# Four engines' queues in another order, and two of twenty score blocks squared on GpSimd

## The chip, the cores and the metric

The kernel runs on all 8 cores of one Trainium2 chip. Each core works alone on half of the tokens of one batch row (with the other batch rows' attention repeated where a later stage needs it); no data passes between cores. The metric is the device time of the slowest core in microseconds (us). Five engines have instruction queues of their own and run them strictly in order: TensorE (PE), VectorE (DVE), ScalarE (ACT), GpSimd (POOL) and SyncE (SP, which starts the DMAs). They wait for each other by semaphores only.

## The reference, cut to what matters

Four sub-layers, each with a residual and a layer norm behind it:

```
x = layernorm(x + taylor_attention(x))    # 4 batches, 1024 tokens, 128 wide, 16 heads
x = layernorm(x + gated_recurrence(x))    # scan over the batch axis
x = layernorm(x + rwkv(x))                # 4 layers of time mixing and channel mixing
x = layernorm(x + sine_ffn(x))            # 128 -> 512 -> 128

# taylor_attention: the feature map is 1, x, x*x; with the causal mask,
#   weight(i, j) = (1 + (q_i . k_j) + (q_i . k_j)^2 / 2) and y_i = sum_j weight * v_j / sum_j weight
# rwkv, per layer:
#   h = layernorm(x); k, v, r = mix(h, shifted h) @ weights
#   wkv = running weighted mean (three scans over time: maximum, denominator, numerator)
#   x = x + (sigmoid(r) * wkv) @ Wo
#   h = layernorm(x); kk = relu(mix(h) @ Wk)^2; x = x + sigmoid(mix(h) @ Wr) * (kk @ Wv)
```

## The kernel before

**Attention** (`attention`). It runs 16 groups, 4 heads of one batch each. A group has 20 score blocks (`BLOCKS`), numbered m = 0 to 19: block m holds the scores of one tile of 128 keys against up to 512 queries, for two or four heads. Most blocks have 1024 elements per partition, four have 768 and two have 512. TensorE computes a block into one of three PSUM slots (`score`), ScalarE squares it from PSUM into SBUF (`square`), VectorE adds 1 and applies the causal mask to the 128-wide diagonal part of 12 of the 20 (`mask`), and TensorE multiplies squared blocks with the values into the PSUM tile `sums` (`add_step`). A slot is free once the block three places earlier has been squared. In the groups of the first three batches one more user comes between the blocks: the projection of a part of q or k for the next batch (`project`), which ScalarE rounds (`high`) and VectorE subtracts (`low`). The last group of each batch, `NORM_GROUP`, also has the attention's output product, its layer norm and transposes of the batch before it. VectorE has to divide finished sums too (`divide`, groups 1 and 2 of a batch), and to take the sums out of PSUM (`sums_out`). The order of the steps on TensorE and VectorE is a hand-written list, `group(g)`; ScalarE goes through m = 0 to 19 in turn; GpSimd does nothing in a group but one power of 8 numbers in a norm group.

**Recurrence** (`recurrence`). It is not touched.

**Mixing and feed-forward** (`mixing_and_feed_forward`). The time axis is cut in 4 chunks of 256 tokens. A round r is one chunk of one layer, 16 rounds in all. Every engine has a list `slot(s)` of steps, each with a lag: `at(s - 2, exp_old)` does step `exp_old` of round s-2 in slot s. So up to five rounds are in flight, and the list order is the queue order. Round r+4 (the same chunk in the next layer) needs `add_channel_mix` of round r. The path of one round is: statistics, power on GpSimd, normalise (`tm_normalise`), turn on TensorE, copy, products for k, v, r, `running_maximum`, the three arguments on GpSimd (`old_argument`, `new_argument`, `lead_argument`), exponentials on ScalarE, `weigh_new` and `weigh_lead` on GpSimd (exponential times v), scans `denominator` and `numerator` on VectorE, logs, `divide`, `output`, `add_time_mix`, a second norm (`cm_normalise`), turn, `copy_ch`, `share_of_ch`, `cmix_k`, `c_keys`, relu and square, `c_values`, `gated_values`, `add_channel_mix`. In the last layer only the last two chunks (c = 0 and 1 in `ff` steps) go the whole way and on into the feed-forward part, whose sine waves need another ScalarE table (loaded in `phase_waves`).

## Time and profile before

| | us |
|---|---|
| median of 3 runs | 592.77 |
| lowest, highest | 591.93, 602.1 |
| profiled execution | 592.62 |
| its span on the slowest core (core 2) | 590.8 |
| spans of the 8 cores | 583.6 to 590.8 |

The stages of core 2: setup and projections to 35 us, attention groups from there to about 345, recurrence to about 400, the 16 rounds from 400 to 567, and the rest of the feed-forward part to 590.8. The busy time of an engine is the sum of its instructions' spans; the instructions of VectorE and ScalarE overlap at their ends by about 0.1 us, so the start of one to the start of the next is what an instruction costs.

### The profile page before, as it was taken

Reading aid. Unit: us, or ns where it says so; the run is one execution under the profiler, and the core shown is the slowest. Engines: PE = TensorE matmul, PEld = TensorE weight load, DVE = VectorE, ACT = ScalarE, POOL = GpSimd, SP = SyncE. Lnnn points to the kernel's source line nnn. Section 1 sums busy time; section 2 is a strip of 40 time slices with the busy share of each in tenths; the row PEclk is TensorE's granted clock in tenths of the full one; section 3 lists DMA queues with packets and bytes.
Section 4 is the critical chain, followed back from the end, with each engine's and each line's share of the span. In section 5 each row is a group of like instructions: output and inputs, shape, how many; then the busy total and the mean of one; then the engine's idle time right before and its main releaser. Section 6 shows DMA issues by size and latency. Waiting matters only on the chain. (4 is left out here: it accounts for less than half of the span.)

```text
span 590.8 us, 10568 instructions; the slowest of 8 cores (583.6 to 590.8 us)
## 1 busy us (share of the span) xinstructions
PE 517.6 (88%) x3500; PEld 277.5 (47%) x3500; DVE 383.7 (65%) x989; ACT 458.2 (78%) x780; POOL 123.6 (21%) x168
## 2 busy tenths in 40 slices
PE   3756999999999999999999998994889898995765
PEld 1622333333334333343333444453678787874554
DVE  2512344544677447675476739648899999987666
ACT  1454899999998999989999862953589898885554
POOL 9000000000001000010000101104556565646243
PEclk9957899999999999999999998997799999998988
DMA  7999968989786978977784129000000000000000
GB/s 187 224 134 244 192 155 163 158 125 180 157 165 96 180 161 181 174 118 160 109 150 75 19 39 250 13 0 1 1 2 1 2 1 2 2 1 1 1 2 18
DMA packets 22263, 56.75 MB, mean 96 GB/s; under 512 B 6209, under 2 KB 8642, under 8 KB 21954
## 3 DMA queue, kind: packets, MB, share of 16 engines
q1 hardware_dynamic: 22178, 56.03, 48.6%
q8 instruction: 28, 0.46, 0.4%
q14 instruction: 25, 0.20, 0.2%
q10 hardware_dynamic: 32, 0.07, 0.1%
HBM read 34.84 MB, written 17.04 MB: 88 GB/s over the span
## 5 line engine op out<-in xcount | busy, mean ns | idle before, releaser
L512 ACT ACTIVATE att_probs<-att_slot 128x1024 f32<-128x1024 f32 (+2 forms) x320 | 269.5, 997 | 23.9 <-PE att_slot L420 17.6
L620 DVE SCALAR_TENSOR_TENSOR att_probs<-att_probs,att_causal 128x256 f32<-128x256 f32 x192 | 96.2, 512 | 110.7 <-ACT att_probs L512 109.3
L450 PE MATMUL att_sums<-att_probs,att_v_strips 128*32 128x512 f32 (+3 forms) x1536 | 160.0, 505 | 0.9 <-issue 0.6
L420 PE MATMUL att_slot<-att_q_rows,att_k_rows 49*128 49x512 f32 (+3 forms) x768 | 131.3, 411 | 16.5 <-DMA att_k_rows<-parts 8.2
L420 PEld LDWEIGHTS att_slot<-att_q_rows,att_k_rows 49*128 49x128 f32 x768 | 64.0, 191 | 142.2 <-ACT att_probs L512 109.1
L121 POOL TENSOR_TENSOR rec_rstd<-rec_var_eps,rec_neg_half 128x8 f32<-128x8 f32 (+1 forms) x8 | 10.3, 1291 | 345.7 <-DVE rec_var_eps L114 345.7
L450 PEld LDWEIGHTS att_sums<-att_probs,att_v_strips 128*32 128x32 f32 x1536 | 33.9, 109 | 51.3 <-issue 43.6
L497 ACT ACTIVATE att_hi<-att_slot 128x1024 fp32r<-128x1024 f32 x16 | 16.4, 1024 | 24.4 <-PE att_slot L376 15.1
L1314 PE MATMUL mix_ring<-mix_c_xk,mix_from_ck 128*128 128x256 f32 x112 | 27.9, 392 | 8.0 <-DVE mix_c_xk L1633 8.0
L533 DVE SCALAR_TENSOR_TENSOR att_lo<-att_slot,att_hi 128x1024 fp32r<-128x1024 f32 x16 | 19.6, 1224 | 19.8 <-ACT att_hi L497 19.8
L594 DVE TENSOR_TENSOR y_strips<-att_sums,att_before 128x512 f32<-128x512 f32 x32 | 21.9, 686 | 12.2 <-PE att_sums L450 12.2
L1331 PE MATMUL mix_ring<-mix_from_cv,mix_relu 128*128 128x128 f32 x224 | 27.5, 276 | 2.5 <-ACT mix_relu L1476 2.4
L1331 PEld LDWEIGHTS mix_ring<-mix_from_cv,mix_relu 128*128 128x128 f32 x224 | 27.0, 192 | 4.0 <-ACT mix_relu L1476 3.4
L1314 PEld LDWEIGHTS mix_ring<-mix_c_xk,mix_from_ck 128*128 128x128 f32 x112 | 20.1, 189 | 12.9 <-DVE mix_c_xk L1633 10.7
L376 PE MATMUL att_slot<-den,att_wq 128*128 128x512 f32 x32 | 17.4, 671 | 9.5 <-DMA att_wk<-in_wkT 9.4
L612 DVE RECIPROCAL att_weight<-den 128x128 f32<-128x128 f32 x24 | 22.7, 944 | 0.0
L1476 ACT ACTIVATE mix_relu<-mix_relu 128x256 f32<-128x256 f32 x56 | 21.8, 419 | 0.4
L1472 ACT ACTIVATE mix_relu<-mix_ring 128x256 f32<-128x256 f32 x56 | 19.6, 375 | 3.0 <-PE mix_ring L1314 3.0
L1599 DVE TENSOR_SCALAR mix_cm_xn<-stream,mix_cm_moments,mix_cm_rstd 128x128 f32<-128x128 f32 x30 | 18.6, 658 | 2.0 <-POOL mix_cm_rstd L1886 1.1
L1898 POOL TENSOR_TENSOR mix_e_old<-mix_top 128x256 f32<-128x256 f32 x16 | 11.1, 695 | 30.3 <-DVE mix_top L1655 30.3
L1926 POOL TENSOR_TENSOR mix_top_sum<-mix_num,mix_lead_v 128x256 f32<-128x256 f32 x15 | 12.4, 824 | 19.5 <-DVE mix_num L1675 19.5
L376 PE MATMUL att_slot<-den,att_wk 128*128 128x512 f32 x32 | 15.7, 612 | 0.1
(251 smaller groups left out, 825.4 us busy)
## 6 DMA issues: line engine op xcount, KB each, us to landing
att_q_rows<-parts SPq DMA_DIRECT2D x96, 128.0 KB, 4.4
att_k_rows<-parts SPq DMA_DIRECT2D x96, 128.0 KB, 7.2
parts<-att_hi SPq DMA_DIRECT2D x16, 512.0 KB, 3.8
parts<-att_lo SPq DMA_DIRECT2D x16, 512.0 KB, 4.6
den<-in_xT SPq DMA_DIRECT2D x4, 512.0 KB, 8.4
rec_x_in_tok<-in_x SPq DMA_DIRECT2D x4, 512.0 KB, 5.8
num<-y_strips SPq DMA_DIRECT2D x63, 32.0 KB
den<-y_strips SPq DMA_DIRECT2D x63, 32.0 KB
```

The source lines that it names most:

```text
L376: mm = nc.tensor.matmul(out[:, a], (wk if k else wq)[:, unit * P:(unit + 1) * P], x_T[:, b * T + a.start:b * T + a.stop], start=True, stop ...
L420: mm = nc.tensor.matmul(slot[:, to:to + queries.stop - queries.start], k_rows[gi % 2][rows, h, keys], q_rows[gi % 2][rows, h, queries], st ...
L450: mm = nc.tensor.matmul(sums[STRIP * h:STRIP * h + STRIP, from_:to], v_strips[:, j, HPG * gi + h, :], probs[i % RING][:, h, from_ - lo_:to ...
L512: nc.scalar.activation(probs_of(m), scores_of(g, m), ACT.Square).then_inc(squared, 1)
L533: nc.vector.scalar_tensor_tensor(lo[n % STAGES][:, :], source[:, :], 1.0 if n % 2 else SCALE, hi[n % STAGES][:, :].bitcast(F32), ALU.mult, ...
L594: nc.vector.tensor_tensor(y_strips[:, gi % 2, halves[a]].rearrange("p (n t) -> p n t", t=P), sums[:, halves[a]].rearrange("p (n t) -> p n ...
L612: nc.vector.reciprocal(weight[:, :], tile_n(den)).then_inc(weight_done, 1)
L620: nc.vector.scalar_tensor_tensor(diag, diag, 1.0, causal[:, None, :].to_broadcast([P, n_heads_of(m), P]), ALU.add, ALU.mult).then_inc(prob ...
L1314: nc.tensor.matmul(bank_of(r, "c_keys", f), w_ck[:, of_layer(r, FFN, f)], of(c_xk, r), start=True, stop=True).then_inc(kk_ready[f], 1)
L1331: mm = nc.tensor.matmul(bank_of(r, "c_values")[:, cols(t)], of(relu[f], r)[:, cols(t)], w_cv[:, of_layer(r, FC * C, f)], start=(f == 0), s ...
L1472: nc.scalar.activation(of(relu[f], r), bank_of(r, "c_keys", f), ACT.Relu).then_inc(relu_done[f], 1)
L1476: nc.scalar.activation(of(relu[f], r), of(relu[f], r), ACT.Square).then_inc(squared[f], 1)
```

## The change

1. In the 12 plain groups (all but the last group of each batch) blocks 10 and 15 are copied from PSUM to SBUF by VectorE (`copy_scores`) and squared there by GpSimd; the PSUM slot is free after the copy. ScalarE no longer squares them.
2. Plain groups get new hand-written lists on TensorE, ScalarE and VectorE; the norm groups keep the old one, without `divide` and `take_own`. The projection moves from behind block 9 to behind block 7.
3. The lists `slot(s)` of all four engines in the mixing stage are permuted, with other lags.
4. The sine table is loaded one slot earlier on ScalarE.

The core of it (the long lists are shown by their effect below):

```diff
+        SHARED = lambda g: () if g % GROUPS == NORM_GROUP else (10, 15)
+        squared_to = lambda g, m: N_BLOCKS * g + m + 1 - shared_to(g, m)
-        PARTS_AT, OUT_AT, TURN_AT = 9, 1, 18
+        PARTS_AT, OUT_AT, TURN_AT = lambda g: 9 if g % GROUPS == NORM_GROUP else 7, 1, 18
...
+            def copy_scores(g, m):
+                dve.wait_ge(scores_ready, N_BLOCKS * g + m + 1)
+                buffer_free(dve, g, BLOCKS[m][0])
+                nc.vector.tensor_copy(probs_of(m), scores_of(g, m)).then_inc(copied, 1)
...
+                for m in SHARED(g):
+                    pool.wait_ge(copied, shared_to(g, m))
+                    nc.gpsimd.tensor_tensor(probs_of(m), probs_of(m), probs_of(m), ALU.mult).then_inc(pool_squared, 1)
...
+                ff(s - 6, copy_x3_T)
+                ff(s - 9, activation_of, 3)
+                if s == FIRST_FF + 6:
+                    phase_waves(nc, act, keep["ff"])
```

**VectorE in a plain group.** Before, from the low part of the projection to the end of a plain group (masks are `att_probs<-att_probs,att_causal`, the two instructions of a division are `att_weight` and `num`):

```order
L533 SCALAR_TENSOR_TENSOR att_lo<-att_slot,att_hi 128x1024
L620 SCALAR_TENSOR_TENSOR att_probs<-att_probs,att_causal 128x4x128
L574 COPY att_v_strips<-num 128x8x4x8
L620 SCALAR_TENSOR_TENSOR att_probs<-att_probs,att_causal 128x2x128
L612 RECIPROCAL att_weight<-den 128x128
L614 TENSOR_TENSOR num<-num,att_weight 128x128
```

Now, in the same place:

```order
L646 SCALAR_TENSOR_TENSOR att_lo<-att_slot,att_hi 128x1024
L738 SCALAR_TENSOR_TENSOR att_probs<-att_probs,att_causal 128x2x128 x2
L732 COPY att_probs<-att_slot 128x4x256
L138 TENSOR_SCALAR stream<-den,rec_own 128x1024
L738 SCALAR_TENSOR_TENSOR att_probs<-att_probs,att_causal 128x4x128 x2
L732 COPY att_probs<-att_slot 128x4x128
L738 SCALAR_TENSOR_TENSOR att_probs<-att_probs,att_causal 128x2x128 x2
```

The low part now comes ahead of the masks of blocks 5 and 6, and the copy of block 10 ahead of the masks of blocks 9 and 10; the mask of block 10 (the second of the pair) waits for GpSimd, and the copy of block 15 stands behind it.

**VectorE in a round of the mixing stage.** Before, from the second norm to the gate:

```order
L1599 TENSOR_SCALAR mix_cm_xn<-stream,mix_cm_moments,mix_cm_rstd 128x128 x2
L1667 SCALAR_TENSOR_TENSOR mix_den<-mix_e_old,mix_den,mix_e_new 128x256
L1675 SCALAR_TENSOR_TENSOR mix_num<-mix_e_old,mix_num,mix_e_new_v 128x256
L1681 TENSOR_TENSOR mix_bottom<-mix_den,mix_lead 128x256
L1701 TENSOR_TENSOR mix_product<-mix_ring,mix_e_cr 128x256
L1633 SCALAR_TENSOR_TENSOR mix_c_xk<-mix_ch,mix_from_c_before_share,mix_c_share 128x256
L1686 TENSOR_TENSOR mix_bottom<-mix_bottom,mix_e_r 128x256
```

Now:

```order
L1745 TENSOR_SCALAR mix_cm_xn<-stream,mix_cm_moments,mix_cm_rstd 128x128 x2
L1815 SCALAR_TENSOR_TENSOR mix_den<-mix_e_old,mix_den,mix_e_new 128x256
L1829 TENSOR_TENSOR mix_bottom<-mix_den,mix_lead 128x256
L1823 SCALAR_TENSOR_TENSOR mix_num<-mix_e_old,mix_num,mix_e_new_v 128x256
L1781 SCALAR_TENSOR_TENSOR mix_c_xk<-mix_ch,mix_from_c_before_share,mix_c_share 128x256
L1849 TENSOR_TENSOR mix_product<-mix_ring,mix_e_cr 128x256
L1834 TENSOR_TENSOR mix_bottom<-mix_bottom,mix_e_r 128x256
```

`cmix_k` (writes `mix_c_xk`) moved ahead of `gated_values` (writes `mix_product`), and the sum of denominator and lead ahead of the numerator.

**ScalarE in a round.** Before, from the exponentials to the copy of h:

```order
L1434 ACTIVATE mix_e_old<-mix_e_old,mix_from_vectors 128x256
L1438 ACTIVATE mix_e_new<-mix_e_new 128x256
L1421 COPY mix_v<-mix_ring 128x256
L1442 ACTIVATE mix_lead<-mix_lead 128x256
L1480 ACTIVATE mix_e_cr<-mix_e_cr 128x256
L1425 ACTIVATE mix_e_r<-mix_e_r 128x256
L1484 ACTIVATE mix_e_cr<-mix_e_cr,mix_one 128x256
```

Now:

```order
L1580 ACTIVATE mix_e_old<-mix_e_old,mix_from_vectors 128x256
L1626 ACTIVATE mix_e_cr<-mix_e_cr 128x256
L1588 ACTIVATE mix_lead<-mix_lead 128x256
L1584 ACTIVATE mix_e_new<-mix_e_new 128x256
L1630 ACTIVATE mix_e_cr<-mix_e_cr,mix_one 128x256
L1567 COPY mix_v<-mix_ring 128x256
L1634 ACTIVATE mix_e_cr<-mix_e_cr 128x256
```

The copy of v, for which GpSimd's `weigh_new` waits, moved from third to sixth place, and the three steps of the channel gate (`mix_e_cr`) to ahead of the copy of ch. TensorE's products keep their cyclic order from round to round but for the order of the four `c_keys`; only the slot's boundary moved.

## Rows read from the trace of the kernel before

**Rows 1.** The page: busy time of each engine, share of the span, instructions.

```profile
PE 517.6 (88%) x3500; PEld 277.5 (47%) x3500; DVE 383.7 (65%) x989; ACT 458.2 (78%) x780; POOL 123.6 (21%) x168
```

**Rows 2.** Windows: busy time of each engine, clock, DMA share, GB/s.

```profile
145.00:166.00 21.00, 20.82 (x162) 7.79 (x158) 15.02 (x28) 20.24 (x24) 0.00 (x0) 1.00 0.86 149
480.00:500.00 20.00, 17.82 (x113) 15.60 (x111) 18.58 (x58) 17.71 (x51) 12.01 (x17) 1.00 0.01 1
```

**Rows 3.** Waits in 60 to 340 us: total us, times, longest.

```profile
PEld att_slot L420 <- ACT att_probs L512: 101.2, 162, 1.6
```

**Rows 4.** Timeline of ScalarE: start, duration, instruction; a plain group, then groups without projection.

```profile
147.84 1.02 ACT L497 ACTIVATE att_hi<-att_slot 128x1024 fp32r<-128x1024 f32 x1 [0.24 <-PE att_slot L376]
149.38 16.73 ACT L512 ACTIVATE att_probs<-att_slot 128x1024 f32<-128x1024 f32 x20 [0.52 <-PE att_sums L450]
...
289.75 36.24 ACT L512 ACTIVATE att_probs<-att_slot 128x1024 f32<-128x1024 f32 x43
```

**Rows 5.** Timeline of TensorE in a plain group.

```profile
164.34 1.98 PE L376 MATMUL att_slot<-den,att_wq 128*128 128x512 f32 x4
166.25 0.50 PE L420 MATMUL att_slot<-att_q_rows,att_k_rows 49*128 49x256 f32 x4
...
168.11 1.07 PE L450 MATMUL att_sums<-att_probs,att_v_strips 128*32 128x384 f32 x16
169.11 0.68 PE L420 MATMUL att_slot<-att_q_rows,att_k_rows 49*128 49x512 f32 x4
169.72 1.06 PE L450 MATMUL att_sums<-att_probs,att_v_strips 128*32 128x512 f32 x8
170.72 0.62 PE L420 MATMUL att_slot<-att_q_rows,att_k_rows 49*128 49x384 f32 x6
```

**Rows 6.** Groups of instructions by form: total us, mean ns, idle before.

```profile
L620 DVE SCALAR_TENSOR_TENSOR att_probs<-att_probs,att_causal 128x512 f32<-128x512 f32 x64 | 44.3, 692 | 47.5 <-ACT att_probs L512 46.6
L533 DVE SCALAR_TENSOR_TENSOR att_lo<-att_slot,att_hi 128x1024 fp32r<-128x1024 f32 x16 | 19.6, 1224 | 19.8 <-ACT att_hi L497 19.8
L1926 POOL TENSOR_TENSOR mix_top_sum<-mix_num,mix_lead_v 128x256 f32<-128x256 f32 x15 | 12.4, 824 | 19.5 <-DVE mix_num L1675 19.5
L1022 POOL TENSOR_TENSOR mix_from_shares<-mix_from_vectors 128x4 f32<-128x4 f32 x4 | 0.8, 203 | 31.3 <-DMA mix_from_cv<-in_cm_vT 31.3
```

**Rows 7.** Timeline of a round of the mixing stage, all engines.

```profile
467.06 0.60 DVE L1599 TENSOR_SCALAR mix_tm_xn<-stream,mix_tm_moments,mix_tm_rstd 128x128 f32<-128x128 f32 x2
467.66 0.73 POOL L1914 TENSOR_TENSOR mix_e_new_v<-mix_e_new,mix_v 128x256 f32<-128x256 f32 x1
467.73 1.42 DVE L1599 TENSOR_SCALAR mix_cm_xn<-stream,mix_cm_moments,mix_cm_rstd 128x128 f32<-128x128 f32 x2
...
471.02 0.39 PE L1322 MATMUL mix_ring<-mix_from_cr_before,mix_ch 128*128 128x128 f32 x2
472.24 1.99 PE L1314 MATMUL mix_ring<-mix_c_xk,mix_from_ck 128*128 128x256 f32 x8 [0.83 <-DVE mix_c_xk L1633]
```

**Rows 8.** Timeline of VectorE: the running maximum of two rounds, nine apart.

```profile
435.75 0.75 DVE L1655 TENSOR_TENSOR_SCAN mix_top<-mix_from_vectors,mix_top,mix_k 128x256 f32<-128x256 f32 x1
...
519.02 0.74 DVE L1655 TENSOR_TENSOR_SCAN mix_top<-mix_from_vectors,mix_top,mix_k 128x256 f32<-128x256 f32 x1
```

**Rows 9.** Timeline of a late round: the scans beside GpSimd.

```profile
531.31 0.75 DVE L1667 TENSOR_TENSOR_SCAN mix_den<-mix_e_old,mix_den,mix_e_new 128x256 f32<-128x256 f32 x1
531.58 1.00 POOL L1914 TENSOR_TENSOR mix_e_new_v<-mix_e_new,mix_v 128x256 f32<-128x256 f32 x1 [0.83 <-ACT mix_v L1421]
532.54 0.72 POOL L1920 TENSOR_TENSOR mix_lead_v<-mix_lead,mix_v 128x256 f32<-128x256 f32 x1
532.67 1.14 DVE L1675 TENSOR_TENSOR_SCAN mix_num<-mix_e_old,mix_num,mix_e_new_v 128x256 f32<-128x256 f32 x1 [0.62 <-issue]
```

**Rows 10.** The chain that ended last, in order of time: start, us, what.

```profile
560.30 0.49 DVE mix_c_xk L1633
...
574.22 1.28 ACT L750
```

More of the change, by code:

```diff
@@ L263, in jobs_after, with jobs_of @@
                 yield ("out" if m == OUT_AT else "turn", b - 1)
+        def jobs_of(g, kind):
+            return [which for m in range(N_BLOCKS) for k, which in jobs_after(g, m) if k == kind]
         USERS = []
@@ L446, in add_step @@
                 else:
-                    pe.wait_ge(squared, squared_to(g, last))
+                    for m in range(last + 1):
+                        if BLOCKS[m][0:2] == (i, a) and (m == last or (m in SHARED(g)) != (last in SHARED(g))):
+                            wait_squared(pe, g, m)
                 from_, to = from_of(i, a), halves[a].stop
@@ new lines, in copy_turned, with group @@
+            def copy_turned(g):
+                for which in jobs_of(g, "turn"):
+                    copy_x1_T(nc, act, keep, which, slot_of("turn", which))
+            def group(g):
+                at(g, square, 0)
+                at(g, square, 1)
+                at(g, square, 2)
+                at(g, square, 3)
+                at(g, square, 4)
+                at(g, square, 5)
+                at(g, square, 6)
+                at(g, square, 7)
+                at(g, high_next)
+                at(g, square, 8)
+                at(g, square, 9)
+                at(g, square, 11)
+                at(g, square, 12)
+                at(g, square, 13)
+                at(g, square, 14)
+                at(g, square, 16)
+                at(g, square, 17)
+                at(g, square, 18)
+                at(g, square, 19)
@@ L525, in _ @@
+            for g in range(N_GROUPS):
+                if g % GROUPS == NORM_GROUP:
+                    norm_group(g)
+                else:
+                    group(g)
         @block.vector
@@ L623, in split_low @@
             def split_low(g):
-                for kind, which in jobs_after(g, PARTS_AT):
-                    low(which, slot_of(kind, which))
+                for which in jobs_of(g, "parts"):
+                    low(which, slot_of("parts", which))
             def own_step(g):
@@ L1836, in slot @@
[L1836 to L1846 removed]
+                at(s - 1, tm_normalise)
@@ new lines, in slot @@
+                mixed_at(s - 3, cm_normalise)
+                ff(s - 5, fs_statistics)
+                at(s - 2, denominator)
+                ff(s - 8, add_wave, 1)
+                ff(s - 8, add_wave, 2)
+                ff(s - 5, fs_aggregate)
+                if s == 1:
+                    finish_sum(nc, dve, keep, 2)
+                mixed_at(s - 2, add_denominator)
+                if s == 1:
+                    finish_rows(nc, dve, keep, 1)
+                at(s - 2, numerator)
+                whole(s - 3, cmix_k)
@@ L1872, in slot @@
                 if s != 1:
                     at(s, tm_statistics)
-            for s in range(ROUNDS + 11):
+                ff(s - 14, normalise_last)
+                whole(s - 3, cap_cr)
+                ff(s - 4, fx_add_eps)
+                ff(s - 10, fo_statistics)
+                if s != 1:
+                    at(s, tm_aggregate)
+                ff(s - 4, centre)
+                ff(s - 8, add_wave, 3)
+                ff(s - 7, add_wave, 0)
+                ff(s - 5, normalise_x3)
@@ L1876, in _ @@
+                if s == 0:
+                    negate_decay()
+                mixed_at(s - 2, add_time_mix)
+                ff(s - 6, round_off, 0)
+            for s in range(ROUNDS + 14):
                 slot(s)
```

352 lines of the change are left out of this document (211 added, 141 removed).

## The prediction

> **What bounds the kernel now.** I read the page first, then the windows, the waits, and timelines of one attention group and one mixing round. The page's shares [rows 1] mix stages with different limits, so they settle nothing by themselves.
>
> In the attention groups TensorE's spans cover nearly everything (20.82 of 21 us) and ScalarE's 20.24 [rows 2]. The waits tell them apart: TensorE's weight loads wait for ScalarE's squares 162 times, 101.2 us in all [rows 3]. ScalarE never waits in a group but around the projection: 0.24, then 1.02 for the rounding, then 0.52, then 20 squares back to back in 16.73 [rows 4]. These four make 18.5 us, the period of a group with a projection. In groups without one 43 squares stand in one unbroken piece of 36.24 us [rows 4], 0.84 each, so such a group lasts 16.6 to 16.9. ScalarE is the bound there.
>
> TensorE is not far behind. A 512-wide step of the weighted sums costs 1.00 from its start to the next instruction, one of 384 and one of 128 together 1.00, two 512-wide score pairs 0.61, the projection 1.91 [rows 5]. A group has sum steps of 6 x 512, 2 x 384, 2 x 256 and 2 x 128 columns, so 6.0 + 2.0 + about 1.1 = 9.1, and 24 score pairs, 12 of them 512 wide (12 x 0.30) and 4 each of 384, 256 and 128 (about 0.28, 0.22, 0.15), so 6.2. Sum: 15.3, with the projection 17.2 to 17.3. ScalarE's lead over TensorE as a bound is thus 1.2 to 1.3 us a group, and no change of ScalarE's work can bring more.
>
> In the mixing stage VectorE is busy 18.58 of 20 us, TensorE 17.82 and ScalarE 17.71 [rows 2]. Nine rounds take 519.02 - 435.75 = 83.3 us, 9.25 each [rows 8]. VectorE's own list, each step at its duration less the 0.1 overlap, comes to 7.6 without waits. Two things lengthen it. The second norm's two `mix_cm_xn` take 1.42 together while the same form for `mix_tm_xn` takes 0.60; beside the slow ones runs GpSimd's `mix_e_new_v` [rows 7]. And `mix_c_xk` stands behind `mix_product`, so TensorE, done with the receptance about 471.24, starts `c_keys` at 472.24 [rows 7]. That is 1.0 us of a TensorE round whose products alone need about 8.0 (9.25 less this wait and some 0.3 at the turn).
>
> **The change part by part.**
>
> *Attention: what ScalarE loses.* Blocks 10 (1024 elements) and 15 (512) at 0.84 a mean block [rows 4] are about 0.9 and 0.5: 1.4 us a group. ScalarE would need 17.1 with a projection and 15.2 without. TensorE becomes the bound at 17.3 and 15.3.
>
> *Attention: what it adds.* Two VectorE copies from PSUM. No such copy is in the trace; the nearest row is the low part, 1024 elements, 1.22 [rows 6], so 1.2 for block 10 and 0.65 for block 15 by half of it. VectorE has 15.0 busy of 21 us in the fuller window [rows 2], 13 of a group's 18.5; 1.9 more fits, though with little room in the six groups that also divide. GpSimd was idle there (0.00 of 21 us) [rows 2]. Its product of two tensors takes 0.20 for 4 elements and 0.82 for 256 at the slowest [rows 6], 0.73 in [rows 7]. A straight line through 0.20 and 0.73 gives 2.3 for 1024 and 1.3 for 512. Four times 0.82 is 3.3, the upper end. The lower end is 2.0, the same line less the spread of such rows. I take 2.3, since the fixed part is seen in a row.
>
> *Attention: where the new wait ends.* Sum step (4,0) needs the mask of block 10. From score 10 the chain is: score 0.3 and its landing 0.2, copy 1.2, the mask of block 9 ahead in the queue 0.69 [rows 6], GpSimd 2.3, mask 0.69, hand-overs 0.2: 5.6 us. TensorE has seven score blocks from 10 to 17 (six or seven pairs and a double one, 2.2) and sum steps of 128, 512, 384 and 256 columns (2.5) to do first, 4.7 to 5.0. So it waits 0.6 to 0.9 there once a group, less what the neighbouring waits for ScalarE would have cost anyway. Copy 15 is held behind the same mask, so block 18 comes just as late and no later. I take 0.6: a period of 17.9 and, without a projection, 16.0. Gain 0.6 a group. Groups 1, 2, 4, 5, 6, 8, 9 and 10 have a projection, 12, 13 and 14 none; group 0 starts under DMA loads and counts nothing; norm groups keep their list. 11 x 0.6 = **6.6 us**. The ends: at 3.3 us for the square the wait grows by 1.0, and 11 x -0.4 is a loss of 4.4; with no wait at all 8 x 1.2 + 3 x 1.3 = 13.5.
>
> *The lock.* Rows show that VectorE and GpSimd hold each other up: `mix_cm_xn` as above, and in a late round `mix_e_new_v` took 1.00 instead of 0.73 when it began inside the denominator scan, and the numerator scan 1.14 instead of 0.74 inside `mix_lead_v` [rows 7, 9]. The Trainium skill, SBUF — State Buffer, section "SBUF: two separate sides", says that VectorE and GpSimd share a port pair under an exclusive lock, and that a VectorE instruction with two SBUF inputs takes part in it against a GpSimd one that reads SBUF. By that rule every mask (two SBUF inputs) would stand still for as long as a GpSimd square runs; the trace agrees for the scans. In the chain above the only masks in that stretch are those that I already put in series, so the sum stays; what it would do to a fuller VectorE is the second rival.
>
> *Rounds.* The copy of v moves behind three other ScalarE steps, so `weigh_new` starts later. `mix_cm_xn` should run free, which gives VectorE 0.8 a round. But `weigh_new` and `weigh_lead` then fall on the scans, as in [rows 9], where the denominator and numerator took 533.81 - 531.31 = 2.5 us instead of 1.4. So some 1.0 comes back, less 0.1 to 0.3 that the sum of denominator and lead now covers. What stays is the order of `cmix_k`: it no longer waits behind `gated_values`, and the four smaller VectorE waits (0.7 a round, 9.25 less 7.6 less the 0.8) mostly go. VectorE's round is 7.6 + 1.0 + 0.15 = 8.75. TensorE at 8.0 plus about 0.4 for the copy of h between the turn and the keys is 8.4, below it. Gain 9.25 - 8.8 = 0.45 a round. The first two rounds and the last two are bound by the latency of one chunk, so 12 rounds: **5.4 us**. The ends: the collisions cost more than before, 0; TensorE's 8.4 is reached, 12 x 0.85 = 10.
>
> *The end.* The chain has the table load of 1.28 (`ACT L750`) ahead of the second chunk's hidden products, and the second-chunk `mix_c_xk` at 560.30 [rows 10]. The load moves into the time when ScalarE waits for the first chunk's hidden products: -1.3. `mix_c_xk` moves ahead of `mix_product`: -0.7. **2.0 us**; ends 0 and 3.
>
> *Nothing for the rest.* The DMAs keep their order; a group's rows are fetched a whole group ahead, at 0.86 of the DMA time now [rows 2], 0.89 at the shorter period.
>
> Sum: 592.6 - 6.6 - 5.4 - 2.0 = **578.6**, against the profiled execution's own 592.62, which is 0.15 below the median of 592.77.
>
> **The rivals.**
>
> *Both floors are reached (0.2).* No wait for mask 10, and the rounds at TensorE's 8.4. For it: ScalarE's 0.76 us around the projection may shrink, and the new order puts four sum steps between score 10 and its use. Against it: VectorE is the fullest engine of the mixing stage. 592.6 - 12 (of the 13.5) - 9 - 2 = 569.6.
>
> *The lock eats the gain (0.27).* Masks wait for whole squares, and in the groups that divide VectorE has 13 + 1.9 plus 2.3 and 0.6 of standing still, 17.8, as much as TensorE. Then the period stays near 18.3 and the scans give back what the norm gained. Attention 2, rounds 2, end 2: 586.6.
>
> *Slower (0.08).* One mechanism: GpSimd's square of block 10 takes twice my line, 4.6 us, since both of its inputs and the masks want the same reads. Every plain group then waits 2.3 us more before sum step (4,0): 11 x (2.3 - 0.6) = 18.7 lost, against 7.4 gained elsewhere: 592.6 + 18.7 - 7.4 = 603.9. It decides from where the attention loses 7.4, 0.67 a group, which is a square of 2.3 + 0.6 + 0.67 = 3.6 us. Slowest row scaled by four: 3.3. Hence unlikely.
>
> **How the numbers follow.** My forecast has 0.45. About 2% (12 us, so 580.8) is what a measurement of this kernel can tell from no change. Of the forecast's 0.45 some 0.3 lies below 580.8; the first rival is all below; the second above it, within 2%; the last mostly above 604. Faster 0.53, same 0.41, slower 0.06. Two in ten left out: the range goes from the middle of the first rival, lowered a little for the bound of 10 us in the rounds, 566, to 591 above the second.
>
> **What would show it.** ScalarE's squares at 18 in a plain group and gaps between them; the rounded part's spacing (18.5 before) at about 17.9, in the last batch 16.0; GpSimd's 24 new products at 2.3 and 1.3; TensorE waiting for VectorE's mask once a group; `mix_cm_xn` at 0.34; the numerator scan above 1.0; the wait ahead of `c_keys` below 0.3; running maxima 8.8 apart; no table load in the last chain. The forecast is wrong if the squares on GpSimd take over 3.3 us, if the masks' mean duration rises, or if the rounds stay at 9.2.

## The result: 1.3% faster, half of what was forecast

The changed kernel takes 586.7 us (median of 19 runs, 582.7 to 596.2) where the kernel before takes 593.3 on the same chips. The ratio is 0.9874, with a 95% interval of 0.9848 to 0.9899: faster by 7.5 us, beyond doubt, but within 2%. (In some runs the cores of one die, four of the eight, have a lower clock and take longer; ratios and the medians over cores leave such runs out, the medians of a kernel's runs do not.) The forecast was 578.6 us, in a range of 566 to 591.

The page's first row, to be held against [rows 1]:

```profile
PE 512.9 (88%) x3500; PEld 276.9 (47%) x3500; DVE 417.4 (71%) x1013; ACT 442.2 (76%) x756; POOL 173.5 (30%) x192
```

ScalarE lost 16 us of work, VectorE gained 34, although the 24 copies account for only 22.9 of that: the other 11 us are, on balance, VectorE's old steps taking longer. Where they do so decided this case.

A table by stage shows it best. Each number is the median over the eight cores of one profiled execution, worked out from the start of the first score block of each group and from the start of each `running_maximum`. "First" are the two intervals from the 1st maximum to the 3rd, "nine" those from the 3rd to the 12th, "last" those from the 12th to the 15th, "end" what follows.

| kernel | groups 1-10 | group 11 | groups 12-14 | to 1st maximum | first | nine | last | end |
|---|---|---|---|---|---|---|---|---|
| before | 187.81 | 21.31 | 49.78 | 84.1 | 18.94 | 84.06 | 25.41 | 55.24 |
| changed | 181.81 | 21.09 | 49.96 | 83.0 | 17.55 | 84.81 | 25.60 | 53.68 |
| attention's part alone | 181.79 | 21.09 | 49.95 | 82.5 | 18.85 | 83.47 | 25.41 | 55.27 |
| mixing's part alone | 187.89 | 21.31 | 49.78 | 84.8 | 17.50 | 84.82 | 25.60 | 53.21 |
| own_step later | 181.15 | 21.08 | 48.74 | 83.9 | 17.63 | 84.81 | 25.60 | 53.87 |
| tm_add_eps later | 181.82 | 21.09 | 49.96 | 83.7 | 17.70 | 82.49 | 25.57 | 52.80 |
| both moves | 181.15 | 21.08 | 48.75 | 84.6 | 17.62 | 82.49 | 25.57 | 53.17 |

The columns of groups, "nine" and "last" repeat within 0.1 us on nearly every core; "first" spreads over up to 0.6 us, and "end" over 0.4 to 2.7. The fourth column says nothing about the change: in nearly every kernel some cores take 82.3 to 83.3 there and others 83.8 to 85.0. Without it the stages give -6.0 - 0.2 + 0.2 - 1.4 + 0.75 + 0.2 - 1.6 = -8.1 us, and the median core indeed went from 587.3 to 578.8. The slowest core, which is what counts, went from 591.0 to 584.5 only.

**Attention after.** Waits in 60 to 340 us of core 2 (total us, times, longest), to be held against [rows 3]:

```profile
PEld att_slot L435 <- ACT att_probs L576: 68.7, 105, 0.8
...
DVE att_probs L738 <- POOL att_probs L841: 16.1, 9, 1.8
...
PEld att_sums L473 <- DVE att_probs L738: 11.8, 41, 1.5
```

TensorE's weight loads wait for ScalarE a third less, and the matmuls themselves no longer do: a plain group with a projection takes 17.64 us (18.51 before) and TensorE has no gap over 0.08 us in it. The timeline of VectorE, GpSimd and TensorE in such a group (start, duration, instruction) holds the new chain:

```profile
163.59 1.23 DVE L732 COPY att_probs<-att_slot 128x1024 f32<-128x1024 f32 x1
...
164.74 0.68 DVE L738 SCALAR_TENSOR_TENSOR att_probs<-att_probs,att_causal 128x512 f32<-128x512 f32 x1
164.90 2.27 POOL L841 TENSOR_TENSOR att_probs<-att_probs 128x1024 f32<-128x1024 f32 x1 [12.82 <-DVE att_probs L732]
...
167.20 0.69 DVE L738 SCALAR_TENSOR_TENSOR att_probs<-att_probs,att_causal 128x512 f32<-128x512 f32 x1 [1.79 <-POOL att_probs L841]
...
168.17 0.64 PE L473 MATMUL att_sums<-att_probs,att_v_strips 128*32 128x256 f32 x8
```

Copy and square cost what was expected (1.23 and 2.27 us). But the mask of block 9, which the prediction put in series, begins ahead of the square and ends beside it, in its usual 0.68. So the mask of block 10 is done at 167.89, and sum step (4,0) starts 0.28 later without a gap.

Group 12 is different. The same view on core 5, the slowest:

```profile
275.27 1.22 DVE L732 COPY att_probs<-att_slot 128x1024 f32<-128x1024 f32 x1 [1.55 <-PE att_slot L435]
...
276.41 1.27 DVE L141 SCALAR_TENSOR_TENSOR stream<-den,rec_own,stream 128x1024 f32<-128x1024 f32 x1
276.57 2.87 POOL L841 TENSOR_TENSOR att_probs<-att_probs 128x1024 f32<-128x1024 f32 x1 [19.18 <-DVE att_probs L732]
...
277.61 2.98 DVE L738 SCALAR_TENSOR_TENSOR att_probs<-att_probs,att_causal 128x512 f32<-128x512 f32 x2
...
280.04 1.08 PE L473 MATMUL att_sums<-att_probs,att_v_strips 128*32 128x256 f32 x8 [1.15 <-DVE att_probs L738]
```

In groups 8 and 12 `own_step` (L138 in group 8, 0.74 us, and L141 in group 12, 1.27 us) stands between the copy and the mask of block 9. The square has begun by then, and the two masks take 2.98 us instead of 1.37: the first, begun at 277.61, ends only 0.55 us after GpSimd is done at 279.44. TensorE waits 1.15 us. (In group 8 the same mask takes 2.38 us and TensorE waits 0.59.) The group takes 17.6 us on seven cores where it took 16.52 before. On core 5 it took 20.14; the windows of that core (PE, PEld, DVE, ACT, POOL busy, granted clock, DMA share, GB/s) show why:

```profile
276.00:278.00 2.00, 2.00 (x24) 0.46 (x12) 2.00 (x3) 2.00 (x3) 1.43 (x1) 1.00 0.52 80
278.00:280.00 2.00, 0.89 (x10) 0.41 (x6) 2.00 (x2) 1.87 (x3) 1.44 (x1) 1.00 0.24 41
280.00:282.00 2.00, 1.96 (x14) 0.68 (x18) 2.00 (x4) 0.11 (x1) 0.73 (x1) 0.52 0.00 0
282.00:284.00 2.00, 2.00 (x16) 0.57 (x12) 1.30 (x2) 1.29 (x2) 0.42 (x1) 0.50 0.00 0
284.00:286.00 2.00, 2.00 (x12) 0.34 (x10) 1.03 (x3) 1.56 (x2) 0.00 (x0) 0.50 0.46 127
```

TensorE had been busy at the upper level, waited, and was then granted half (0.50 to 0.52, the 1.2 GHz level) for nearly 7 us. One more place where masks meet GpSimd costs nothing: in six of the twelve plain groups (0, 1, 2, 4, 8 and 12) a 128x256 mask meets the square of block 15 and takes 1.26 us instead of 0.42; groups 1 and 2 are no longer for it than groups 5 and 6, whose masks keep their time.

**The rounds after.** Windows of core 5, to be held against the second of [rows 2]:

```profile
480.00:500.00 20.00, 18.51 (x114) 15.81 (x113) 19.73 (x61) 15.99 (x49) 13.48 (x18) 1.00 0.01 2
```

VectorE is busy 19.73 of 20 us, against 18.58. A round now takes 9.42 us every time; before it took 9.34 on average over the same nine, one of which lasted 9.94. (The prediction's 9.25 is over nine other rounds, from the 4th maximum to the 13th [rows 8]; the table begins with the 3rd.) The timeline of VectorE and GpSimd in one round of core 0:

```profile
469.79 0.76 DVE L1815 TENSOR_TENSOR_SCAN mix_den<-mix_e_old,mix_den,mix_e_new 128x256 f32<-128x256 f32 x1
470.07 0.99 POOL L2066 TENSOR_TENSOR mix_e_new_v<-mix_e_new,mix_v 128x256 f32<-128x256 f32 x1 [0.92 <-ACT mix_v L1567]
470.58 0.76 DVE L1829 TENSOR_TENSOR mix_bottom<-mix_den,mix_lead 128x256 f32<-128x256 f32 x1
471.03 0.91 POOL L2072 TENSOR_TENSOR mix_lead_v<-mix_lead,mix_v 128x256 f32<-128x256 f32 x1
471.27 1.21 DVE L1823 TENSOR_TENSOR_SCAN mix_num<-mix_e_old,mix_num,mix_e_new_v 128x256 f32<-128x256 f32 x1
472.40 0.45 DVE L1781 SCALAR_TENSOR_TENSOR mix_c_xk<-mix_ch,mix_from_c_before_share,mix_c_share 128x256 f32<-128x256 f32 x1
472.56 0.88 POOL L2078 TENSOR_TENSOR mix_top_sum<-mix_num,mix_lead_v 128x256 f32<-128x256 f32 x1 [0.63 <-DVE mix_num L1823]
...
473.11 0.61 DVE L1834 TENSOR_TENSOR mix_bottom<-mix_bottom,mix_e_r 128x256 f32<-128x256 f32 x1
...
476.16 0.64 POOL L2055 TENSOR_TENSOR mix_e_new<-mix_k,mix_top 128x256 f32<-128x256 f32 x1
476.19 0.64 DVE L1739 TENSOR_SCALAR mix_tm_var_eps<-mix_tm_moments 128x2 f32<-128x2 f32 x1
...
478.70 0.60 DVE L1745 TENSOR_SCALAR mix_cm_xn<-stream,mix_cm_moments,mix_cm_rstd 128x128 f32<-128x128 f32 x2
```

`cm_xn` is free of GpSimd, as forecast: 0.60 for two instead of 1.42 [rows 7]. But four other steps now meet it: the numerator 1.21 instead of 0.72, the sum of denominator and lead 0.76 instead of 0.39, the second `mix_bottom` 0.61 instead of 0.42, and `tm_var_eps`, which handles two numbers per partition, 0.64 instead of 0.15. Together +1.54 us, against 0.82 saved. The rest of the balance is the waits: VectorE was idle 0.66 us a round before and is idle 0.13 now.

**The end.** ScalarE's timeline on core 0: the table load now stands behind the first chunk's copy and 2.4 us ahead of the second chunk's.

```profile
562.15 1.28 ACT L896 ACT_TABLE_LOAD   x1
...
565.87 0.37 ACT L1638 COPY mix_x_T<-mix_ring 128x256 f32<-128x256 f32 x1 [0.24 <-PE mix_ring L1485]
```

### The profile page after: what moved, and what is told of

Same layout as the page of the kernel before. It is cut to its first block and busy times, and to the rows that moved or that the text cites. A ratio compares the mean times of both kernels' runs of the same rounds, so it can differ in the third digit from the quotient of the medians.

```text
span 584.9 us, 10593 instructions; the slowest of 8 cores (572.7 to 584.9 us)
## 1 busy us (share of the span) xinstructions
PE 512.9 (88%) x3500; PEld 276.9 (47%) x3500; DVE 417.4 (71%) x1013; ACT 442.2 (76%) x756; POOL 173.5 (30%) x192
## 5 line engine op out<-in xcount | busy, mean ns | idle before, releaser
L576 ACT ACTIVATE att_probs<-att_slot 128x1024 f32<-128x1024 f32 (+2 forms) x296 | 258.0, 972 | 28.4 <-PE att_slot L435 25.1
L473 PE MATMUL att_sums<-att_probs,att_v_strips 128*32 128x512 f32 (+3 forms) x1536 | 156.9, 504 | 2.3 <-DVE att_probs L738 1.7
L738 DVE SCALAR_TENSOR_TENSOR att_probs<-att_probs,att_causal 128x256 f32<-128x256 f32 x192 | 101.5, 552 | 64.5 <-ACT att_probs L576 45.8
L435 PE MATMUL att_slot<-att_q_rows,att_k_rows 49*128 49x512 f32 (+3 forms) x768 | 124.0, 406 | 17.1 <-DMA att_k_rows<-parts 8.5
L435 PEld LDWEIGHTS att_slot<-att_q_rows,att_k_rows 49*128 49x128 f32 x768 | 61.8, 190 | 130.3 <-ACT att_probs L576 72.1
L841 POOL TENSOR_TENSOR att_probs<-att_probs 128x1024 f32<-128x1024 f32 (+1 forms) x24 | 41.6, 1735 | 234.9 <-DVE att_probs L732 234.9
L391 PE MATMUL att_slot<-den,att_wq 128*128 128x512 f32 x32 | 19.3, 734 | 9.6 <-DMA att_wk<-in_wkT 9.3
L732 DVE COPY att_probs<-att_slot 128x1024 f32<-128x1024 f32 (+1 forms) x24 | 22.9, 953 | 3.7 <-PE att_slot L435 3.6
L1460 PEld LDWEIGHTS mix_ring<-mix_c_xk,mix_from_ck 128*128 128x128 f32 x112 | 20.1, 189 | 4.9 <-DVE mix_c_xk L1781 2.2
L1454 PE MATMUL mix_ring<-mix_from_o,mix_gated 128*128 128x128 f32 x60 | 11.6, 321 | 8.7 <-DVE mix_gated L1840 8.7
L1823 DVE TENSOR_TENSOR_SCAN mix_num<-mix_e_old,mix_num,mix_e_new_v 128x256 f32<-128x256 f32 x16 | 18.6, 1163 | 0.9 <-POOL mix_e_new_v L2066 0.7
```

What stands on the lines that cost most here:

```text
L435: mm = nc.tensor.matmul(slot[:, to:to + queries.stop - queries.start], k_rows[gi % 2][rows, h, keys], q_rows[gi % 2][rows, h, queries], st ...
L473: mm = nc.tensor.matmul(sums[STRIP * h:STRIP * h + STRIP, from_:to], v_strips[:, j, HPG * gi + h, :], probs[i % RING][:, h, from_ - lo_:to ...
L576: nc.scalar.activation(probs_of(m), scores_of(g, m), ACT.Square).then_inc(squared, 1)
L732: nc.vector.tensor_copy(probs_of(m), scores_of(g, m)).then_inc(copied, 1)
L738: nc.vector.scalar_tensor_tensor(diag, diag, 1.0, causal[:, None, :].to_broadcast([P, n_heads_of(m), P]), ALU.add, ALU.mult).then_inc(prob ...
L841: nc.gpsimd.tensor_tensor(probs_of(m), probs_of(m), probs_of(m), ALU.mult).then_inc(pool_squared, 1)
```

## The experiments

Ratios are to the kernel before, on the same chip, with 95% intervals. Stage times are medians over the eight cores of one profiled execution, as in the table.

### The two parts apart

First kernel: everything up to the recurrence from the changed kernel, the rest from the kernel before. Second: the reverse.

> The attention part of the change alone; the recurrence, the mixing rounds and the feed-forward part are those of the kernel before. If the two parts add up, the attention gives all that the stage table of the changed kernel shows for it: groups 1 to 10 shorter by 6.0 us together (17.64 instead of 18.51 in a plain group), groups 12 to 14 longer by 0.2 (49.95 instead of 49.78), and rounds of 9.25 as before: about -6 on the median core, and on the slowest core -4 to -6. Rival: the gain at the entry of the mixing stage (1.1 us from the last group to the first maximum) also belongs to the attention's order; then -7 on the median core. If the wait behind group 12's square starts the lower clock by itself, some cores show group 12 at 20 instead of 17.6 here too.

> The mixing and feed-forward part of the change alone, with the attention of the kernel before. If the rounds are bound by VectorE's list with what GpSimd adds to it, a steady round takes 9.42 us as in the changed kernel (9.25 to 9.35 before), the first two rounds gain 1.4 and the end 1.5: -2 us in all, too little for a clear verdict. Rival: the rounds are slower in the changed kernel because TensorE's clock or the attention's end leaves them in another state; then they would take 9.25 or less here and the gain would be 3 to 4 us.

Measured: 0.9907 (0.9883 to 0.9931) and 0.9961 (0.9940 to 0.9982), so -5.5 and -2.3 us; their sum, -7.8, is the whole change's -7.5. The attention's part gives the whole 6.0 us of groups 1 to 10 and takes nothing back in the rounds; with the old mixing lists behind it the nine rounds are even 0.6 shorter (83.47), which the whole change does not show, and why was not looked into. The rounds of 9.42 come from the mixing lists alone, so the second rival fell; what that part brings lies in its first two rounds (-1.4) and in the end (-2.0). The first rival stays open: its 1.1 us lie in the column that scatters by more than that, and the median core of the first kernel gained 6.6 us, between the 6 and the 7 of the two forecasts.

### What the sharing brings, and what the order

```diff
- SHARED = lambda g: () if g % GROUPS == NORM_GROUP else (10, 15)
+ SHARED = lambda g: ()                                         # first kernel: ScalarE squares all
+ SHARED = lambda g: () if g % GROUPS == NORM_GROUP else (10,)  # second: block 15 back on ScalarE
```

The squares go back into ScalarE's list in their places, and the copies leave VectorE's.

> The changed kernel with its new lists, but ScalarE squares all 20 blocks of a plain group (no copy, nothing on GpSimd). If the squares taken from ScalarE are what shortens the groups, a plain group with a projection goes back to 18.5 and one without to 16.7 (20 squares at 0.84 and 1.7 around the projection), and groups 1 to 10 take 187 to 188 instead of 181.8. Rival: the new order, with the projection behind block 7, alone takes the pauses around the projection away; then a group with a projection is at 17.7 to 18.0 without any sharing, and groups 12 to 14 take 49.8.

Measured: 0.9973 (0.9945 to 1.0002); plain groups at 18.31 with a projection and 16.87 without (16.63 before), groups 1 to 10 at 185.91, groups 12 to 14 at 50.61. ScalarE on core 2, by timeline:

```profile
145.07 14.90 ACT L576 ACTIVATE att_probs<-att_slot 128x1024 f32<-128x1024 f32 x18
160.42 1.03 ACT L561 ACTIVATE att_hi<-att_slot 128x1024 fp32r<-128x1024 f32 x1 [0.46 <-PE att_slot L391]
161.34 9.54 ACT L576 ACTIVATE att_probs<-att_slot 128x1024 f32<-128x1024 f32 x11
```

One pause of 0.46 is left of the two of 0.24 and 0.52 in [rows 4]. So the order is worth 0.2 us a plain group with a projection and costs 0.2 without one; the sharing is worth 0.7 in both. Group 11, a norm group, takes 21.09 here too, so its 0.2 also comes from the lists. Neither rival of this run came whole: the order alone gives part of the gain, the sharing most of it.

> The changed kernel with block 10 alone on GpSimd; ScalarE squares block 15 again (0.5 us). TensorE showed no gap in a plain group of the changed kernel, so it sets 17.64 there, and ScalarE had about 18.5 - 1.4 = 17.1 to do: with block 15 back it is at 17.6. I expect 17.64 to 17.8 with a projection and 16.2 to 16.4 without: block 15 brings nothing or little, and half of the GpSimd work would do. Rival: ScalarE is still the bound of the changed kernel's groups; then they grow by 0.5, to 18.1.

Measured (one run): 17.64 and 16.17, groups 1 to 10 at 181.81, the same as with both blocks. With 0.5 us more work ScalarE changes nothing, so not ScalarE but TensorE is the bound of the changed kernel's plain groups, at 17.64 and 16.17, and block 15's trip through VectorE and GpSimd brings nothing.

### own_step out of GpSimd's way

```diff
                 at(g, copy_scores, 10)
-                at(g, own_step)
                 at(g, mask, 9)
...
                 at(g, mask, 15)
+                at(g, own_step)
```

> The changed kernel with one step of VectorE's plain list moved: own_step (it adds 1.27 us in groups 8 and 12 only) stands behind the mask of block 15 instead of ahead of the mask of block 9. Theory: own_step pushes the mask of block 9 into GpSimd's square of block 10, where it takes 2.3 us instead of 0.68, and TensorE waits 1.15 for it in group 12 and 0.59 in group 8. Then group 12 falls from 17.6 to 16.2 and group 8 from 18.5 to 17.8, -2.0 us on every core, and no core shows group 12 at the lower clock (20.1 us on the slowest core of the changed kernel's profile), so the slowest core gains up to 5. Rival: VectorE is simply too full in these groups; then the wait moves to a later mask and the gain is below 0.7.

Measured: 0.9861 (0.9822 to 0.9901). Group 8 fell from 18.5 to 17.88, group 12 from 17.6 to 16.39 on all eight cores; groups 1 to 14 are 1.9 us shorter, as expected. The interval is too wide to show 1.9 us in the time itself; the stages do. No core shows group 12 at 20 us, as expected; the slowest core, which might have gained up to 5, went from 584.5 to 582.1 in four runs. VectorE was not too full: its order was wrong.

### GpSimd works twice as long

```diff
+                    if m == 10:
+                        nc.gpsimd.tensor_tensor(probs_of(m), probs_of(m), probs_of(m), ALU.add).then_inc(pool_squared, 1)
+                        pool.wait_ge(pool_squared, pool_to(g, m) - 1)
```

The added operation doubles block 10 ahead of its square, so this kernel's result is not the reference's; it is for timing alone.

> The changed kernel with an added operation of GpSimd on block 10 of each plain group ahead of its square (the block is doubled first, so the weights of that block are four times what they should be), so that the copy of block 10 is followed by about 4.6 us of GpSimd instead of 2.27. If masks stand still while GpSimd works, the masks behind the copy of block 10 come 2.3 us later, and with no slack ahead of sum step (4,0) a plain group takes 17.64 + 2.3 = 19.9; each us of slack that TensorE has there is a us less. I expect 1.3 us of slack at most: 18.6 to 19.9 in groups with a projection. The prediction's slower rival puts this case at 2.3 us a group above the 17.9 forecast less 0.6, so 19.9 as well. Rival (no lock, only the data's own wait): mask 9 keeps 0.69 and only mask 10 is late: 18.2 or below. Second question: if a wait of TensorE in a group brings the lower clock, cores show a granted clock well below 1.00 in the attention groups here.

Measured (one run): 625.7 us, groups 1 to 10 at 208.6, most plain groups with a projection at 21.3: +3.7 where 2.3 was the most expected. The timeline of core 0, at a granted clock of 1.00:

```profile
127.94 1.22 DVE L733 COPY att_probs<-att_slot 128x1024 f32<-128x1024 f32 x1
...
129.24 2.27 POOL L843 TENSOR_TENSOR att_probs<-att_probs 128x1024 f32<-128x1024 f32 x1 [32.89 <-DVE att_probs L733]
...
131.59 1.89 POOL L845 TENSOR_TENSOR att_probs<-att_probs 128x1024 f32<-128x1024 f32 x1
...
133.52 0.69 DVE L739 SCALAR_TENSOR_TENSOR att_probs<-att_probs,att_causal 128x512 f32<-128x512 f32 x1 [3.76 <-POOL att_probs L845]
134.13 0.68 DVE L733 COPY att_probs<-att_slot 128x512 f32<-128x512 f32 x1
134.26 0.64 PE L474 MATMUL att_sums<-att_probs,att_v_strips 128*32 128x256 f32 x8 [1.67 <-DVE att_probs L739]
```

TensorE waits 1.67 us for the mask of block 10, then for what queued behind it (the copy of block 15 and four masks back to back).

The 3.7 us are two things, and the groups of single cores tell them apart. Where a core had a granted clock of 1.00 over the whole group, groups 1 and 9 took 19.4 us (cores 2, 5 and 7, and core 3) and group 4 took 19.75 (five cores), against 17.64 and 17.96 in the changed kernel: +1.8. At a mean clock of 0.90 in the group, groups 1 and 9 took 21.2 to 21.3: another 1.8 to 1.9. So the wait alone is inside the expected 18.6 to 19.9. The chain from the copy to the end of the square became 1.96 us longer (5.54 instead of 3.58) and the group 1.8: the changed kernel had only some 0.2 us of slack there. The second question is answered too: after such waits the clock fell on every core, 0.914 to 0.933 on average (0.947 to 0.962 in the changed kernel).

It also shows the price of a meeting on GpSimd's side: the square as second operation, with no mask beside it, took 1.89; the changed kernel's square, which meets the end of a mask, takes 2.27.

### tm_add_eps behind the statistics

```diff
-                if s != 2:
-                    at(s - 1, tm_add_eps)
...
                 mixed_at(s - 3, cm_statistics)
+                if s != 2:
+                    at(s - 1, tm_add_eps)
```

> The changed kernel with one step of VectorE's mixing list moved: tm_add_eps (two numbers per partition, 0.15 us before, 0.64 now) stands behind cm_statistics instead of ahead of it, so that it issues when GpSimd's new_argument has ended. Theory: VectorE's list sets the round (busy 19.8 of 20 us), and this step stands still beside GpSimd until its instruction ends. Then a round loses about 0.45 of 9.42, to 9.0, over some 11 rounds: -5 us. Rival 1: the round is a loop through GpSimd (the power that follows tm_add_eps starts later and the loss is handed on): 9.3 to 9.4, no gain. Rival 2: cm_statistics stands still in its place; then the step's time only moves and the round stays at 9.42.

Measured: 0.9813 (0.9769 to 0.9856, from three runs); nine rounds 82.49 instead of 84.81, so 9.165 each, a gain of 0.26 where 0.42 was expected. The end's 52.80 is within its scatter from core to core (52.3 to 54.0; in the changed kernel 53.1 to 54.1). Timeline of core 0:

```profile
471.39 0.63 POOL L2055 TENSOR_TENSOR mix_e_new<-mix_k,mix_top 128x256 f32<-128x256 f32 x1
471.53 0.49 DVE L1727 BATCH_NORM_STATS2 mix_cm_stats<-stream 128x6 f32<-128x128 f32 x2
471.94 0.15 DVE L1739 TENSOR_SCALAR mix_tm_var_eps<-mix_tm_moments 128x2 f32<-128x2 f32 x1
```

The step is back at 0.15, and the statistics beside GpSimd are not lengthened (0.47 to 0.49 for two), so rival 2 fell. Rival 1 holds in part: `cm_xn` starts 0.67 us behind `tm_xn` instead of 0.51, just after GpSimd's power for the second norm has ended (473.65). A further 0.1 is lost between `add_time_mix` and the statistics that read its result and now follow it directly.

### The late copy of v, and cmix_k

```diff
                 at(s - 2, exp_old)
+                at(s - 2, exp_new)        # first kernel: both from further down
+                at(s - 2, copy_v)
...
-                whole(s - 3, cmix_k)      # second kernel
                 whole(s - 4, gated_values)
+                whole(s - 3, cmix_k)
```

> The changed kernel with ScalarE's copy of v and exp_new directly behind exp_old, as in the kernel before. Theory of the prediction: weigh_new then starts earlier and falls on cm_xn again, so cm_xn grows from 0.34 to about 0.75 each (two in a round), while the numerator scan falls from 1.21 towards 0.72 and the sum of denominator and lead from 0.76 to 0.39. VectorE's list changes by +0.8 -0.5 -0.4 = 0: the round stays at 9.4 within 0.1. Rival: the late copy is what made the rounds longer than before; then they fall to 9.25 or below.

Measured: 0.9848 (0.9811 to 0.9885); a round of 9.53, +0.11. VectorE and GpSimd on core 2:

```profile
476.56 1.09 DVE L1745 TENSOR_SCALAR mix_tm_xn<-stream,mix_tm_moments,mix_tm_rstd 128x128 f32<-128x128 f32 x2
476.84 0.72 POOL L2066 TENSOR_TENSOR mix_e_new_v<-mix_e_new,mix_v 128x256 f32<-128x256 f32 x1
...
477.57 1.02 DVE L1745 TENSOR_SCALAR mix_cm_xn<-stream,mix_cm_moments,mix_cm_rstd 128x128 f32<-128x128 f32 x2
...
479.63 0.75 DVE L1823 TENSOR_TENSOR_SCAN mix_num<-mix_e_old,mix_num,mix_e_new_v 128x256 f32<-128x256 f32 x1
```

The exchange is as the theory says: the two norms give 0.5 and 0.4 back, the numerator falls to 0.75 and the sum to 0.42, in all +0.1. The late copy (with `exp_new`) gains that 0.1 a round and no more; it chooses which steps meet GpSimd.

> The changed kernel with gated_values ahead of cmix_k again on VectorE, as in the kernel before. Theory: VectorE's list sets the round and both steps issue without a wait, so only the start of c_keys moves by 0.4 us and the round stays at 9.42, within 0.05: the order of cmix_k, for which the prediction gave 0.45 a round, brings nothing. Rival: TensorE or ScalarE's relu chain is as close a bound; then the round grows by 0.3 to 0.5, to 9.8.

Measured: 0.9916 (0.9885 to 0.9947); a round of 9.60, +0.18: neither 9.42 nor 9.8. Core 2 (`mix_product` is gated_values, `mix_c_xk` is cmix_k):

```profile
477.15 0.39 DVE L1849 TENSOR_TENSOR mix_product<-mix_ring,mix_e_cr 128x256 f32<-128x256 f32 x1
477.30 0.72 POOL L2078 TENSOR_TENSOR mix_top_sum<-mix_num,mix_lead_v 128x256 f32<-128x256 f32 x1 [0.63 <-DVE mix_num L1823]
477.46 0.85 DVE L1781 SCALAR_TENSOR_TENSOR mix_c_xk<-mix_ch,mix_from_c_before_share,mix_c_share 128x256 f32<-128x256 f32 x1
```

`cmix_k`, with all its inputs in SBUF, meets GpSimd's sum and takes 0.85 instead of 0.45, while `gated_values`, which reads one input from PSUM, stays at 0.39 (in the changed kernel, where it begins 0.22 us inside that sum, at 0.41). The second `mix_bottom`, now clear of GpSimd, falls from 0.61 to 0.41. Together +0.20, which is the round's +0.18: that placement is what the order of these two is worth. TensorE's wait ahead of `c_keys` is back, at 0.6 to 0.7 us, but the round's length is accounted for without it.

The end takes 53.74 us here, as in the changed kernel (53.68).

### The sine table

```diff
-                if s == FIRST_FF + 6:
+                if s == FIRST_FF + 7:
                     phase_waves(nc, act, keep["ff"])
```

> The changed kernel with the sine table loaded one slot later on ScalarE, as in the kernel before (FIRST_FF + 7). If the load of 1.28 us stands on the last chain there, the time from the last running maximum to the end grows from 53.2 - 53.7 by 1.3 to about 54.9 us; the kernel before has 55.2. Rival: the order of the other steps brought the whole gain of 1.5 to 2 at the end and the load is hidden in either place: 53.2 to 53.7 stays.

Measured (one run): the end takes 55.60 us (54.3 to 56.2 over the cores) instead of 53.68 (53.1 to 54.1). The load's place alone is worth 1.9 us by the medians, give or take the scatter, so it covers the whole gain of the end.

### Both moves together, a version faster than either

> The changed kernel with both moves: own_step behind the mask of block 15, tm_add_eps behind cm_statistics. If the two are independent (one in the attention, one in the rounds), the stages show both: groups 1 to 10 181.15, groups 12 to 14 48.75, nine rounds 82.5, together 4.2 us less than the changed kernel on every core and 12 to 14 less than the kernel before on the median core: a ratio near 0.977. Rival: the later clock takes part of it back (a stage at the lower clock on the slowest core); then the ratio stays at 0.981 to 0.985 while the stages of undisturbed cores show the whole gain.

Measured: **580.6 us**, 0.9781 (0.9752 to 0.9809), faster than the kernel before by 2.2% (the interval reaches to both sides of 2%) and than the changed kernel by about 1%. Stages as in the table: the two moves are independent.

> The changed kernel with both moves (own_step behind the mask of block 15, tm_add_eps behind cm_statistics) and block 10 alone on GpSimd. If TensorE sets the plain groups, as the run with block 10 alone showed, nothing is lost without block 15: groups 1 to 10 at 181.1 to 181.2, groups 12 to 14 at 48.6 to 48.8, nine rounds 82.5, and a time within 0.3% of the run with both moves and both blocks (ratio 0.978). Rival: with own_step out of the way ScalarE becomes the bound of groups 8 and 12 with block 15 back; then these two groups grow by 0.3 to 0.5 each and the ratio is 0.98.

Measured: 581.7 us, 0.9807 (0.9759 to 0.9855). Groups 1 to 10 at 181.18, 12 to 14 at 48.77, nine rounds 82.49: stage for stage the same with block 10 alone shared, and the intervals overlap.

## Why the forecast was twice the gain

The sum had three terms, 6.6 + 5.4 + 2.0. On the median core they came to about 6.0, 0.5 and 1.6, and the slowest core gained 2.0 us less than that core.

*Attention, forecast 6.6, measured 6.0 (187.81 + 21.31 + 49.78 against 181.81 + 21.09 + 49.96).* Near in size, but by errors against each other. The wait of 0.6 for the mask of block 10 did not come in most plain groups, since the mask of block 9 is not in series with the square (shown by the timeline); six of them gained 0.87 instead of 0.6, down to TensorE's bound. That bound is 17.64, not 17.3: the sum over TensorE's instructions was 0.3 too low. Without a projection it is 16.17, not 15.3, and groups 13 and 14 gained only 0.46; gaps of TensorE make 0.27 of the difference, the rest is not explained. Groups 4, 8 and 12 were counted like the others, but gained 0.55, -0.1 and -1.1. In group 4 TensorE has one gap of 0.30 us near the start, where it waits for a square of ScalarE's; what delays that was not looked into. In 8 and 12 it was `own_step`, which the listing ahead of the prediction showed between the copy and the mask (L138) and which the chain left out (shown by its move). So the eleven groups gave 5.5. The other 0.5 came, unforecast, from the norm groups 3, 7 and 11 (0.1, 0.2, 0.2). Squares of 2.27 and 1.15 us were as forecast.

*Rounds, forecast 5.4, measured 0.5: the step that failed.* It is the balance of "0.8 a round gained, some 1.0 given back by the scans, and the smaller waits of 0.7 go". The saving came (0.82) and the waits mostly went (0.66 to 0.13 a round). But what meets GpSimd was given only to the two scans, +1.0. The measured +1.5 has the sum of denominator and lead, the second `mix_bottom` and `tm_var_eps` in it, and the saving "of 0.1 to 0.3 by the sum that covers" was a cost of 0.37. By the prediction's own sum, 7.6 + 1.5 + 0.15 and the 0.13 of waits left is 9.4, the 9.42 measured. With VectorE as the bound these meetings count, though not always in full: moving `tm_add_eps` shortened it by 0.49 us and the round by 0.26. The moves of `tm_add_eps`, `copy_v` and `cmix_k` show that the round follows which steps meet GpSimd: 9.17, 9.53 and 9.60 instead of 9.42. TensorE's wait ahead of `c_keys`, for which the order of `cmix_k` was valued, went as forecast and was not what set the round. And the 0.5 is luck in part: the twelve rounds that were to gain 5.4 lost 0.9 (nine +0.75, last +0.2), while the first two, counted as nothing because one chunk's latency binds them, gained 1.4.

*The end, forecast 2.0, measured 1.6.* Near, and half for the reason given. The table load, priced at 1.3, is worth 1.9 alone. The other 0.7, for `mix_c_xk` ahead of `mix_product`, did not show: with the old order of the two the end is as long (53.74 against 53.68).

*The slowest core.* The median core gained 8.5 us and the slowest 6.5; the distance between them rose from 3.6 us (38 runs of the kernel before) to 4.9 (14 runs). What can add to it is group 12. With the wait of 1.15 us in that group, in the changed kernel and six experiments that keep it, 10 of 56 profiled cores took about 20 us for it instead of 17.6 (four of the ten in one execution); in all ten the half clock began within 0.3 us of the wait's end. Without the wait, in the kernel before and five experiments, none of 48 did. So the wait starts the drop. Why in one core of six stays open. That the drop is what spreads the cores is not shown: the distance is 5.0 in 4 runs with `own_step` moved, 4.0 in 5 with both moves and 5.4 in 6 with block 10 alone, all without the wait, and 3.6 in the 6 runs of the attention's part alone, which has it. What holds the slowest core back stays open.

*The rivals.* "Both floors are reached" held in most plain groups, at a higher floor, and nowhere in the rounds. "The lock eats the gain", at 586.6 us, gave the right number, with its price in another place: it forecast attention 2, rounds 2, end 2. In the attention only groups 8 and 12 paid; in the rounds the meetings took nearly the whole gain. The slower rival was right in kind: with GpSimd busy twice as long the kernel is slower, 625.7 us against its 603.9. It priced the wait at 2.3 us a group, which is 1.8, and left out the clock, which cost as much again.

*The signs.* Seen as forecast: squares on GpSimd, `cm_xn`, the numerator above 1.0, no wait left ahead of `c_keys`, the table load. Missed: rounds of 8.8, 17.9 and 16.0 a group (17.64 and 16.17), and TensorE's wait for a mask in every group. Of the three signs that were to show the forecast wrong, two came: the masks' mean duration rose (692 to 741 ns for 128x512, 421 to 458 for 128x256), and the rounds stayed above 9.2. The squares did not take over 3.3 us.

## What to carry to other kernels

When VectorE and GpSimd both work from SBUF, plan their lists as one: write down for each GpSimd step which VectorE steps can meet it, and put beside it those that read PSUM, or statistics, which here were lengthened by 0.02 us at most. Moving a product away from one step is no gain until it is known which steps it meets instead, and a step of two numbers can cost more than one of 256 (0.64 us against 0.45). After an engine's bound is lifted, look first at the groups whose list has one step more than the others: here one step in two groups of fourteen, and one 0.15 us step in each round, held 4 of the 12 us that could be had.

## What the runs showed of the hardware

- The steps that GpSimd lengthened were those with all inputs in SBUF: a mask 2.38 instead of 0.69 us, `cmix_k` 0.85 instead of 0.45, and a `TENSOR_SCALAR` of two elements 0.64 instead of 0.15. The one that comes first is not lengthened, the other is: the denominator scan kept 0.75 while `mix_e_new_v`, begun inside it, went from 0.73 to 0.99. The Trainium skill, SBUF — State Buffer, section "SBUF: two separate sides", says that whichever of the two starts first holds the shared pair for its whole instruction and that the other blocks; by that rule the trace agrees for the masks in group 12, which waited until the square's end, and nearly for the numerator: begun 0.67 us before `mix_lead_v` ended, it took 0.49 more.
- A `TENSOR_TENSOR` with one PSUM input kept its time beside GpSimd (0.41, begun 0.22 us inside `mix_top_sum`; 0.39 elsewhere), and batch-norm statistics nearly so (0.49 for two instead of 0.47).
- A wait of 1.15 us of TensorE amid full work was followed by half the clock for nearly 7 us, on 10 of 56 cores; a group of 17.6 us then took about 20.1. With waits of 1.67 us in every plain group the clock fell on all eight cores, and a group took 21.3 us at a mean clock of 0.90 against 19.4 at 1.00.
- On GpSimd a product of 1024 elements takes 1.89 us alone and 2.27 where it meets the end of a mask (2.87 behind the 1.27 us of `own_step`); one of 512 takes 1.15.
